# Placing the next chunk's first-layer matmuls after the current chunk's last layer, in the coupling-network stage of an attention kernel

## What was changed

The first layer of chunk k+1 is emitted at another place of the loop: behind the fourth layer of chunk k and ahead of the broadcast of chunk k. Since the helper also emits the ScalarE evictions of the first layer and the weight loads, those move with it: ScalarE now has tanh of chunk k before them. VectorE's order is unchanged, and so is the amount of work.

```diff
                     vCast.inc(inst)
                     emit_h1(0)
-                if chunk_idx + 1 < 24:
-                    emit_h1(chunk_idx + 1)
                 TE.wait_ge(sH1e.h, NF * (chunk_idx + 1))
                 for f2 in range(4):
                     slot = 2 + (h2_g % 2)
...
                 inst = VE.tensor_scalar(out=cr[:], in0=thr[:], scalar1=ap_[0:1, 0:1],
                                         scalar2=bp[0:1, 0:1], op0=AOP.mult, op1=AOP.add)
                 vCR.inc(inst)
+                if chunk_idx + 1 < 24:
+                    emit_h1(chunk_idx + 1)
                 TE.wait_ge(vCR.h, vCR.n)
                 if chunk_idx > 0:
                     TE.wait_ge(vMUL.h, chunk_idx * 8)
```

## The program it belongs to

```python
def _coupling_net(h, w1, b1, w2, b2, w3, b3, w4, b4):
    h = _gelu(h @ w1 + b1)      # 1024 -> 1024
    h = _gelu(h @ w2 + b2)      # 1024 -> 512
    h = _gelu(h @ w3 + b3)      # 512 -> 256
    return jax.nn.sigmoid(h @ w4 + b4)   # 256 -> 1
...
out = x
for _ in range(NUM_CYCLES):     # 3
    tf = _coupling_net(out, ...)
    combined = 0.7 * gf + 0.3 * tf
    coupling = BASE_COUPLING + adaptive_range * (combined - 0.5) * 2.0
    out = out + coupling * _twist(out)
...
x = x + s * silu(out)
```

## Baseline

| what | value |
|---|---|
| time, median of 2 runs | 3165.91 us (3165.08 to 3166.73) |
| profiled execution, its own time | 3163.76 us |
| span of the profiled core | 3162.2 us |
| spans of the 8 cores | 3153.6 to 3162.2 us |
| PE busy | 2196.1 us (69%) |
| ACT busy | 1469.6 us (46%) |
| DVE busy | 812.1 us (26%) |
| first to last multiply of the updates (L797) | 1811.9 to 2873.0 us |

### Profiler output for the unedited kernel

One profiled execution on the slowest core, in us unless ns is written; L12 is line 12 of the kernel. 1 busy time (PEld: TensorE's weight loads), 2 busy tenths in 40 slices (PEclk: granted clock), 3 DMA queues, 4 the chain that ended last, 5 costly groups with the idle time before them and its releaser, 6 DMA issues.

```text
span 3162.2 us, 33939 instructions; the slowest of 8 cores (3153.6 to 3162.2 us)
## 1 busy us (share of the span) xinstructions
PE 2196.1 (69%) x9380; PEld 942.3 (30%) x9380; DVE 812.1 (26%) x1339; ACT 1469.6 (46%) x2366; POOL 100.9 (3%) x150
## 2 busy tenths in 40 slices
PE   0238898989998899988865665565565565563666
PEld 0223333333333333322214321222222222221454
DVE  2574321111000100000006323223223223316333
ACT  0213667877898899999960121221221222224000
POOL 0000000000000000000000000000000000000333
PEclk9669999999899999999985787877887787786555
DMA  9501100000000000000024432332332232222665
GB/s 179 162 0 35 42 21 14 15 14 8 8 8 8 8 8 8 8 8 8 8 50 159 113 74 53 74 74 57 70 80 54 66 80 57 64 67 70 199 200 180
DMA packets 343980, 190.30 MB, mean 60 GB/s; under 512 B 303419, under 2 KB 321981, under 8 KB 343694
## 3 DMA queue, kind: packets, MB, share of 16 engines
q1 hardware_dynamic: 323470, 160.08, 19.2%
q0 software_dynamic: 3696, 11.27, 2.5%
q10 hardware_dynamic: 16640, 16.78, 1.8%
HBM read 165.30 MB, written 36.96 MB: 64 GB/s over the span
## 4 chain that ended last, share of the span: by engine, by line
PE 49%; ACT 14%; DVE 13%; issue 10%; DMA 7%; DVEq 4%; POOL 1%; ACTq 1%; SPq 0%; another core or an unknown queue 0%; POOLq 0%
PE PA L690 12%; ACT PBUF L452 11%; PE PC L444 5%; PE PA L444 4%; PE PBp L725 4%; PE PA L376 3%; PE PD L426 3%; PE PC L376 2%; PE PBp L426 2%; PE PD L428 2%; DMA W2S<-w2b_s 2%; DMA XT<-x 2%; DVE STATE L806 2%; DVE TMP L797 2%; DVE SBF L777 2%
## 5 line engine op out<-in xcount | busy, mean ns | idle before, releaser
L452 ACT ACTIVATE PBUF<-PC,ebias_s 128x512 bf16<-128x512 f32 x979 | 657.7, 754 | 174.3 <-PE PC L444 124.3
L452 ACT ACTIVATE PBUF<-PA,ebias_s 128x512 bf16<-128x512 f32 x965 | 648.3, 753 | 112.2 <-PE PC L444 54.7
L690 PE MATMUL PA<-SBF,W1S 128*128 128x512 bf16 x1536 | 383.3, 416 | 318.5 <-DVE SBF L777 314.8
L701 ACT ACTIVATE H<-PA,b1c_s 128x512 bf16<-128x512 f32 x192 | 131.9, 687 | 738.3 <-PE PA L690 738.3
L444 PE MATMUL PC<-QT,KT 64*128 64x512 bf16 x979 | 346.3, 388 | 65.5 <-ACT PBUF L452 46.6
L444 PE MATMUL PA<-QT,KT 64*128 64x512 bf16 x965 | 322.1, 389 | 40.9 <-ACT PBUF L452 23.2
L690 PEld LDWEIGHTS PA<-SBF,W1S 128*128 128x128 bf16 x1536 | 160.0, 105 | 558.1 <-issue 410.2
L426 PE MATMUL PD<-PBUF,VB 128*65 128x512 bf16 x528 | 208.2, 394 | 21.1 <-ACT PBUF L452 12.1
L428 PE MATMUL PD<-PBUF,VB 128*65 128x512 bf16 x528 | 207.3, 393 | 0.0
L725 PE MATMUL PBp<-H,W2S 128*128 128x512 bf16 x768 | 178.9, 384 | 36.3 <-DMA W2S<-w2b_s 36.0
L783 DVE TENSOR_SCALAR cr<-thr,ap_,bp 1x512 f32<-1x512 f32 x24 | 12.8, 534 | 722.2 <-ACT thr L769 722.2
(11 more groups left out here) (103 smaller groups left out, 1911.0 us busy)
## 6 DMA issues: line engine op xcount, KB each, us to landing
W1S<-w1b_s SPq DMA_DIRECT2D x192, 256.0 KB, 2.9
W2S<-w2b_s SPq DMA_DIRECT2D x96, 256.0 KB, 2.8
XTs<-x SPq DMA_DIRECT2D x8, 2048.0 KB, 29.6
sraw_s<-SRW SPq DMA_DIRECT2D x64, 256.0 KB
XT2s<-x SPq DMA_DIRECT2D x16, 1024.0 KB, 5.1
XT<-x SPq DMA_DIRECT2D x32, 512.0 KB, 4.2
SINB<-sraw_s ACTq DMA_DIRECT2D x16, 1024.0 KB, 5.6
out<-OUT SPq DMA_DIRECT2D x32, 512.0 KB, 2.9
```

The source lines that it names most:

```text
L452: inst = SE.activation(out=PB_[slot][:], in_=RING[r], func=AF.Exp, bias=ebias[:, h * 32 + nt: h * 32 + nt + 1], scale=1.0 / 32.0)
L690: inst = TE.matmul(HALF[slot][:], W1S[wslot][:, ft * 128:(ft + 1) * 128], sbf[:, ft * TC:(ft + 1) * TC], start=(ft == 0), stop=(ft == NF - 1))
L701: inst = SE.activation(out=h1buf[:, f1 * TC:(f1 + 1) * TC], in_=HALF[slot][:], func=AF.Gelu, bias=b1c[:, f1:f1 + 1])
```

## Forecast, written ahead of the run

The prediction took a serial loop, not an engine, to bound the coupling-network stage. Per chunk 14.6 + 14.1 + 1.6 = 30.3 us against 47.5, 22 times, counted as 370 us less: 2796 us, range 2770 to 2850.

## Timing with the edit

The kernel now needs 11.7% less time.

The kernel after takes 2801.46 us (median of 11 runs, 2798.62 to 2896.96); the kernel before takes 3169.25 us (median of 10 runs). The ratio is 0.8834, with a 95% interval of 0.8813 to 0.8855. A few runs of either kernel were disturbed and are left out of the ratio, which is why the highest time is so far above the median. In the profiled execution the 8 cores span 2787.0 to 2794.1 us; before they spanned 3153.6 to 3162.2 us.

The account below looks back on a forecast made before the run.

Parts of the forecast that it names:

- The path: Coupling-network chunk period: update and cast 14.6, first layer 14.1, broadcast 1.6 us; 30.3 against 47.5 us, 17.2 less.
- The step from the summed 378 us to 370: 22 periods times 17.2 us gave 378 us; counted as 370 because some periods are shorter (mean idle 14.3 us).
- Layers 2 to 4 fit beside the update: TensorE's layers 2 to 4, 13.55 us, were to run beside VectorE's 14.62 us of update and cast.
- The hidden tanh: The 1.8 us tanh path ahead of the broadcast was to hide under the next chunk's first layer.
- with no long idle time ahead: First layer's 64 matmuls were to take 14 to 14.5 us, 14.1 taken; if the clock gain fails, 2.1 us per chunk return.
- The strongest way to slower: Granted clock at half throughout: 106 large matmuls cost 0.21 us more each, 22 us per chunk, 3270 us; slower had chance 0.02.

## Afterwards

### Why the prediction was right

The forecast was 2796 us (2770 to 2850) with 0.97 for faster; the kernel takes 2801.46 us, down from 3169.25. The main cause is the one that it named: with the next chunk's first layer moved behind layer 4, TensorE no longer stands idle while VectorE updates STATE and casts. It runs layers 2 to 4 in that time, whose input is ready. TensorE's idle time ahead of the first layer fell from 314.8 to 25.6 us. With the new order kept, but a wait for the cast put back ahead of layer 2, the kernel took 3119.13 us: 318 of the 368 us were lost by this one wait (some 36 of them, an estimate from the mean lengths of the layers, by slower matmuls behind the idle time and not by the lost overlap itself).

**The path.** The sum went by one period: update and cast 14.6, first layer 14.1, broadcast 1.6 us, 30.3 in all. Measured are 14.3 us from the broadcast's end to the first layer's start, 14.0 us (in half the chunks) or 15.6 us (in the other half) for the first layer, 14.8 on average, 1.12 us for the broadcast, and 30.13 us for the mean period. The path was right. Two terms were too large, by 0.8 us together, and one too small, by 0.7 us; that they cancel, so that the forecast lands within 6 us, is luck. The step from the summed 378 us to 370 was a judgement, and a fair one: with the mean period of 47.0 us before, in place of the 47.5 us of the one chunk read, the sum gives 367.

**Layers 2 to 4 fit beside the update, barely.** They are done 13.0 to 13.5 us after the broadcast, against 14.3 us for update and cast. The forecast rested on this comparison. With half the update left out (5.45 us per chunk) the old order gained 107 us and the new one 40 us: before, every microsecond of the update was on the path; after, only the last 1.2 us or so are, before the layers bind.

**The hidden tanh.** The 1.79 us for tanh and cr ahead of the broadcast are gone. With the overlap blocked, the new order was still 50 us faster than the old, and 22 x 1.79 = 39 us is this wait. The rest is the broadcast, 1.12 us in place of a mean of 1.56 before, 10 us in all. The slow start only moved there: the first layer took 13.99 us instead of a mean of 16.05, and layers 2 to 4 took 15.48 instead of 13.46.

**The clock.** The step that was mis-sized is the first layer "with no long idle time ahead": it took the clock for fully restored in every chunk, since gaps of 1.0 to 1.6 us had left it at 1.00 before. In the new order the clock of the stage rose from 0.79 to 0.97, not 1.00. In 11 of 22 periods the first layer began at the lower of the two clocks (1.2 instead of 2.4 GHz; in the one shown the granted clock was 0.59 over the first 3 us) and took 15.4 to 15.7 instead of 13.97 us, some 18 us in all. The idle time ahead was 1.19 us in the period shown, no longer than gaps that had done no harm. When half the update was left out, this idle time was gone and so was every slow start of the first layer, at a clock of 1.00; one of layer 2 stayed, behind a wait of 2.06 us for weights. At full clock, 64 matmuls in 13.97 us are 218 ns each, or 216 ns from start to start (the last one alone takes 0.38 us). The Trainium skill, "TensorE: Matmul & The Clock Gate", section "Back-to-back issue gap", gives about 216 ns for an isolated matmul of 512 columns at full clock, and 131 ns as measured in a sustained stream of weight loads and matmuls. This first layer is such a stream, with a weight load for each matmul; its 216 ns agree with the first figure and not with the second.

**How much of the gain is clock.** The mean lengths of the parts of a period, over 22 periods before and after, split the 16.87 us. Layers 2 to 4, 13.46 us before, are off the path; the 1.79 us for tanh and cr are too. The first layer went from 16.05 to 14.77 us and the broadcast from 1.56 to 1.12 us. (These make 16.97; the rows overlap by 0.1.) The last two are the same matmuls at a higher clock: 1.7 us per period, 38 us in all, a tenth of the gain. The costliest group of the stage, from the pages before and after, says the same, 28.3 us for the first layers (busy time, mean ns of one, idle time):

```profile
L690 PE MATMUL PA<-SBF,W1S 128*128 128x512 bf16 x1536 | 383.3, 416 | 318.5 <-DVE SBF L777 314.8
L690 PE MATMUL PA<-SBF,W1S 128*128 128x512 bf16 x1536 | 355.0, 394 | 29.4 <-DVE SBF L775 25.6
```

The old order with 60 unused matmuls in the idle stretch had a clock of 0.95 and took 3140.82 us, a ratio of 0.9866 (0.9807 to 0.9926), 0.7 to 1.9% less against 11.7% for the change. For the worth of a full-speed TensorE in the old order this is a bound from one side: the filler held up the first layer a little, and in 7 of 22 periods layer 2 still started slowly. Its undisturbed periods were 2.5 us shorter than the mean before, which would make 55 us.

**The strongest way to slower** was a clock held at half by the denser load, 3270 us. Nothing of this was seen. The granted clock of the stage was 0.79 before and higher in every other kernel: 0.83 with the overlap blocked, 0.83 with half the update in the old order, 0.95 with the unused matmuls, 0.97 after, 1.00 with half the update in the new order.

### What to carry to other kernels

Where a loop has a recurrence over two engines, look in the timeline for the long idle time of one engine, and ask which of its later instructions already have their inputs; moving one block in program order can be worth more than any faster instruction. Compare the length of what is moved with the length of what is waited for: here 13.0 to 13.5 against 14.3 us hides nearly all of it, and tells at once that shortening the update further can bring only about 1 us per chunk, plus the clock. When the two are this close, count the small idle time that is left with a slow start behind it: 1.2 us of idle time cost another 1.7 us in every second chunk.

### What the runs showed of the hardware that was not expected

- Idle time of the same length ahead of the first layer was followed by half clock in one chunk and by full clock in another. At 2125.60 it was 1.19 us, with a first layer of 15.66 us and a granted clock of 0.76 in the first 7 us. At 2067.03 it was 1.19 us too; the clock stayed at 1.00 and the first layer took 13.97 us. On the 8 cores, gaps of 0.77 to 1.59 us came ahead of slow first layers and gaps of 0.35 to 1.48 us ahead of fast ones. The length of the last gap does not decide it alone; what does was not tried. Timeline of TensorE and a window, in the kernel after:

```profile
2067.03 13.97 PE L690 MATMUL PA<-SBF,W1S 128*128 128x512 bf16 x64 [1.19 <-DVE SBF L775]
```

```profile
2067.00:2074.00 7.00, 6.97 (x33) 3.22 (x34) 0.39 (x1) 2.06 (x3) 0.00 (x0) 1.00 0.39 89
```

- The Trainium skill, "TensorE: Matmul & The Clock Gate", section "A second HAM failure mode: psum-queue depth-cycling", tells of frequent short idle times between groups of matmuls that make the clock go back and forth between its two levels. This trace agrees in what is seen, though its idle time is a wait for the cast: 11 slow starts of the first layer in 22 periods, and none once that idle time was gone.
- A wait for weights can cost twice, and does not always. With half the update left out of the old order, layer 2 waited 2.0 to 2.8 us for weights 12 times. Seven times it then took 5.1 to 5.3 us for 16 matmuls (2.59 us of wait, 5.26 us), and five times 3.61 us (2.77 us of wait). Why the waits became longer there was not tried.
